# Blocks closed without GpSimd's drain, and the last down projection but one moved between two up halves

**Profiler page.** How to read it: one execution, slowest core, us unless ns; L and a number is a source line. 1 busy time by engine, 2 the same in 40 slices (tenths; PEclk the granted TensorE clock), 3 DMA queues, 4 the chain that set the end, 5 groups by cost and what they waited for, 6 DMA issues and landing times. The chain is left out here.

```text
span 1080.1 us, 17889 instructions
## 1 busy us (share of the span) xinstructions
PE 971.3 (90%) x6268; PEld 823.2 (76%) x6269; DVE 610.3 (57%) x1272; ACT 487.0 (45%) x731; POOL 275.0 (25%) x260
## 2 busy tenths in 40 slices
PE   5899989989999999876787799889998899999994
PEld 3687878868888888554676678767785799999994
DVE  5586859952223213679798899747675522222221
ACT  2544432121111111687675778264452556565650
POOL 3000000033444442160015110300000344444442
PEclk8899999999999999889999899979999999999998
DMA  5600022015667564002000010044114323232331
GB/s 142 209 6 21 21 92 67 20 57 153 199 171 216 166 165 97 1 1 78 1 1 2 1 39 2 2 163 179 40 40 145 99 46 49 49 49 49 49 44 20
DMA packets 67814, 79.67 MB, mean 74 GB/s; under 512 B 12656, under 2 KB 52171, under 8 KB 67755
## 3 DMA queue, kind: packets, MB, share of 16 engines
q1 hardware_dynamic: 54123, 60.27, 17.0%
q0 software_dynamic: 13632, 18.62, 10.2%
HBM read 60.73 MB, written 17.83 MB: 73 GB/s over the span
## 5 line engine op out<-in xcount | busy, mean ns | idle before, releaser
L2981 PEld LDWEIGHTS ps<-room,xn_sb 128*128 128x128 f32 x1248 | 145.5, 192 | 2.7 <-issue 0.8
L2981 PE MATMUL ps<-room,xn_sb 128*128 128x128 f32 x1248 | 146.1, 275 | 0.6 <-issue 0.6
L269 POOL TENSOR_TENSOR norm_vec<-norm_vec,powers 128x4 f32<-128x4 f32 (+3 forms) x27 | 28.8, 1067 | 376.0 <-DVE norm_vec L263 375.1
L3048 ACT ACTIVATE xn_sb<-w_L_ffn_w 128x1024 f32 x78 | 82.3, 1059 | 20.7 <-DVE f_te L3145 10.8
L2934 POOL DMA_INDIRECT out_x<-f_yo,f_give x39 | 62.0, 1589 | 111.0 <-DVE f_yo L3177 107.9
L3171 DVE TENSOR_TENSOR room<-room,ps 128x512 f32<-128x512 f32 x39 | 26.8, 687 | 111.3 <-PE ps L2981 111.3
L2287 PE MATMUL ps<-b_room,room 128*128 128x256 f32 x384 | 85.6, 380 | 3.7 <-DVE room L2677 1.6
L2677 DVE TENSOR_TENSOR room<-room,ps 128x1024 f32<-128x1024 f32 x24 | 29.3, 1219 | 104.0 <-issue 83.8
L2287 PEld LDWEIGHTS ps<-b_room,room 128*128 128x128 f32 x384 | 72.6, 190 | 14.1 <-issue 1.8
L430 PE MATMUL ps<-a_vblk,a_pT 128*128 128x51 f32 (+1 forms) x640 | 77.0, 277 | 0.0
L2493 ACT ACTIVATE room<-ps 128x1024 f32<-128x1024 f32 x24 | 24.5, 1023 | 115.8 <-PE ps L2267 115.8
(11 more groups left out here) (388 smaller groups left out, 2049.3 us busy)
## 6 DMA issues: line engine op xcount, KB each, us to landing
w_L_ffn_w<-in_L_ffn_w SPq DMA_DIRECT2D x24, 512.0 KB, 8.9
b_room<-in_L_ffn_Wg SPq DMA_DIRECT2D x16, 512.0 KB
b_room<-in_L_ffn_Wu SPq DMA_DIRECT2D x16, 512.0 KB
b_room<-in_L_ffn_Wd SPq DMA_DIRECT2D x16, 512.0 KB, 6.3
xn_rows<-xn_sb SPq DMA_DIRECT2D x8, 512.0 KB, 2.9
x_sb<-in_x SPq DMA_DIRECT2D x4, 512.0 KB, 6.5
xn_sb<-in_L_ffn_w SPq DMA_DIRECT2D x2, 1024.0 KB, 7.6
x_sb<-acc_rows SPq DMA_DIRECT2D x4, 512.0 KB, 5.6
```

The source lines that it names most:

```text
L2981: m = pe.matmul(ps[:, banks[p], f * P:(f + 1) * P], wb[p][:, n, i, f * P:(f + 1) * P], xsT[p][:, i * P:(i + 1) * P], start=(i == 0), stop= ...
L3048: act.activation(wb[p][:, n, :, :], w[:, e, :, :], ACT.Copy).then_inc(w_sb, 1)
```

**Old kernel.**

| what | value |
|---|---|
| time, median of 3 runs | 1079.58 us |
| span of the profiled execution | 1080.1 us |
| TensorE busy | 971.3 us, 90% |
| VectorE busy | 610.3 us, 57% |
| ScalarE busy | 487.0 us, 45% |
| GpSimd busy | 275.0 us, 25% |
| last store issued by GpSimd, start | 1069.73 us |

**Computes.**

```python
def _L3_ffn_ref(hidden_states, wg, w1, w3, w2):
    TOP_K = 2
    ...
    router_logits = x @ wg.T
    probs = jax.nn.softmax(router_logits, axis=-1)
    topk_w, topk_idx = jax.lax.top_k(probs, TOP_K)
    topk_w = topk_w / jnp.sum(topk_w, axis=-1, keepdims=True)
    expert_w = jnp.sum(jax.nn.one_hot(topk_idx, E, dtype=x.dtype) * topk_w[..., None], axis=1)
    h1 = jnp.einsum('th,eih->tei', x, w1)
    h3 = jnp.einsum('th,eih->tei', x, w3)
    y = jnp.einsum('tei,ehi->teh', jax.nn.silu(h1) * h3, w2)
    out = jnp.einsum('te,teh->th', expert_w, y)
...
x = x + jnp.tanh(g_xattn[3]) * _L3_xattn_ref(_layernorm(x), ctx_1024, ctx_1024, ...)
x = x + jnp.tanh(g_ffn[3]) * _L3_ffn_ref(_layernorm(x), ...)
```

**Patch.** All seven blocks are opened with a flag that leaves out GpSimd's drain at their closing. In the top-2 block TensorE projects tile 37 down between the two up halves of tile 38, where it came after both; VectorE gives tile 37 back before it forms the hidden rows of tile 38, where it came after.

```diff
-    with nc.Block() as block:
+    with nc.Block(no_gpsimd_drain=True) as block:
```

(the same in load, multihead, align_and_ternary, expert_choice_ffn, top2_ffn and clear_semaphores), and in top2_ffn:

```diff
-                def tile(j, p, before, there, between=None):
+                def tile(j, p, before, there, between=None, early=False):
 
                     pe.wait_ge(xt_sb, j + 1)
                     pe.wait_ge(silu, j + 1)
                     up(j, p, 0, UP1, h1_ps)
                     if between is not None:
                         between()
+                    if early:
+                        down(j - 1, 1 - p, expert_of(j - 1))
                     pe.wait_ge(h_sb, j + 1)
                     up(j, p, 1, UP3, up_ps)
...
                 tile(NTILE - 2, 1, True, None)
-                tile(NTILE - 1, 0, True, None)
+                tile(NTILE - 1, 0, False, None, early=True)
                 down(NTILE - 1, 0, expert_of(NTILE - 1))
...
                 tile(NTILE - 2, 1, True, False)
-                tile(NTILE - 1, 0, True, False)
+                give_back(NTILE - 2, 1)
+                hidden(NTILE - 1, 0)
                 give_back(NTILE - 1, 0)
```

**Estimate beforehand.** The prediction took GpSimd's last drain and the chain of waiting stores at the end to lie on the path: 6.4 + 0.7 = 7.1 us off 1079.6, so 1072.5 us, range 1070.8 to 1076.0 us.

**Effect.** Faster: a run takes 0.75% less time than it did.

| what | before | changed |
|---|---|---|
| time, median | 1079.95 us (16 runs, 1077.92 to 1089.88) | 1072.72 us (16 runs, 1071.01 to 1079.02) |
| ratio, 95% interval | | 0.9925 [0.9908, 0.9942] |
| span of the profiled execution | 1080.1 us | 1071.8 us |
| start of the last store | 1069.73 us | 1067.55 us |
| from there to the end of the span | 10.37 us | 4.25 us |

The changed kernel is faster by 0.58 to 0.92 per cent; the medians differ by 7.2 us.

A forecast was written before the change was run, and what follows sets the result against it.

The forecast's parts named there:

- the drain costs 6.4 us at the end: Closing of the last block: GpSimd's drain runs after all transfers landed, nothing else beside it; dropping it gains 6.4 us.
- the other drains cost nothing: Closings of the other six blocks: expert-choice waits for TensorE until 582.5 us, five close by another engine or load queue; no gain.
- its work does not come back later: Kernel end: no later wait replaces the drain; otherwise only 0.7 us is left, 1078.9 us, no change (the same: 0.11).
- an undrained queue does not stall: Last stage: the slower case was one stall of 15.2 us less some 2.5 us slack, about 1085 us (slower: 0.04).
- the projection moved forward is worth 0.7 us: Last two tiles: tile 37's scaling starts earlier, but stores follow each other at 4.61 us, so 0.7 us gained, not 1.9.
- second term: The order of the last two tiles, with tile 37 projected one up half earlier: 0.7 us of the forecast gain.

**Why the prediction was right, and where a step was not.**

**The main cause.** The kernel got faster because GpSimd no longer drains at the end of the last block. That drain took 6.43 us, from 1073.4 to 1079.8 us, after every transfer had landed and every other engine was through; without it the time from the last store's start to the end of the span fell from 10.37 to 4.25 us, and that from its landing to the end from 6.85 to 0.42 us. With the drain removed in the last block alone the kernel took 1075.53 us against 1081.73 us for the kernel before (ratio 0.9950 [0.9925, 0.9975]); with it removed in the six other blocks alone, 1081.93 us (1.0006 [0.9979, 1.0033]).

**That the drain costs 6.4 us at the end: right.** The tail lost 6.1 to 6.3 us in all three profiles without it. The forecast took from the profile that nothing ran beside this drain, which is what made its whole length a gain.

**That the other drains cost nothing: right within what can be measured.** The 15.2 us drain of the expert-choice block looks the larger, but TensorE's own work and drain ended at 582.5 us, 2 us behind it, and the block closed at 582.6 us with it and at 582.7 us without it. The drains of load, the two attentions and the align-and-ternary block ended 3.8 to 5.5 us before another engine's, and the one that was last in its block took 0.05 us. With the drain removed in the six blocks no change was measured, though a gain below 2.3 us is not excluded by the times alone.

**That its work does not come back later: right.** Inside the span nothing took its place: the closing instructions follow the last landing within 0.4 us. Outside neither: the device time is 1.7 to 1.9 us longer than the span of its own execution with the drain and without it (in the changed kernel 1073.49 us for a span of 1071.8 us, in the one with the last drain kept and the six others removed 1079.56 us for 1077.7 us).

**That an undrained queue does not stall: right.** The 39 stores of the last stage have the same 1.59 us median on GpSimd as before. The one difference seen is in the kernel with the six other drains removed and the last kept: its last drain took 6.84 us instead of 6.43. That this is work left over from the undrained transfers is not shown.

**That the projection moved forward is worth 0.7 us: not borne out.** This term was the one that missed. GpSimd issues a tile's store only when the store before it has landed; tile 37 was to be ready 1.9 us earlier, of which this chain of stores was to let 0.7 us through. The term took tile 36's store as starting on time, 1.51 us into the last tile, and 4.61 us from store to store after it. The interval held there (4.62 us twice; with only the order changed it was 4.62 and 4.28 us). But the store of tile 35 took 5.45 us to land instead of the 3.8 us median, so that of 36 started 2.58 us into the last tile, and the last store came 0.4 us later than in the profile before, counted from the same point. With only the order changed, the store of 35 took 5.14 us, the last store came 11.17 us into the last tile against 11.42 us before, and the time was 0.9992 [0.9964, 1.0019] of the kernel before. The old order could take a late store: in the kernel with the drain removed in the last block alone, that of tile 35 landed after 4.7 us and tile 36's store was 0.3 us late, yet the last store came after 11.23 us, because tile 37 was ready later anyhow. The new order has tile 37 waiting for that landing, so lateness goes straight through to the end.

What held that store up can be seen: one transfer of 16 KB on the instruction queue runs beside it in all six traces, and the store landed 1.0 to 1.2 us after the end of that transfer each time. With the old order the transfer started 1.83 to 2.21 us after the store and the store landed after 3.94 to 4.70 us; with the new order, 2.61 and 2.65 us, and 5.45 and 5.14 us. The forecast had no term for it. Whether the new order moves that transfer or the two traces met it by chance is open. The times cannot decide on this term, as their interval holds a gain of 0.7 us as well as none.

**The sum.** 7.1 us were forecast and the medians moved by 7.2 us. In the traces 6.1 to 6.4 of it are the drain; in the timed runs the last drain alone gave 6.2 us between the medians, with an interval from 2.7 to 8.1 us. The remaining microsecond is not shown: the kernel with all drains removed and the old order took 1076.42 us (0.9945 [0.9917, 0.9974]), an interval that overlaps with that of the whole change (0.9925 [0.9908, 0.9942]). That the sum came within 0.1 us is in part luck, and no evidence for its second term.

**What to carry to other kernels.**

Look at what each engine does behind the last landing: an instruction there counts in full, however little it is of the busy time, while a longer one of the same kind in the middle may be hidden behind another engine. Before speeding up what feeds a chain of stores that wait for each other, look at the interval from store to store: the input can only come early by as much as that chain is idle, here an estimated 0.7 us (a step of 5.30 us between the stores of tiles 36 and 37, less the 4.61 us that a store takes when it waits for the one before) of the 1.8 us by which tile 37 was ready earlier. That idle time also takes up a late landing, and it is gone when the input comes early. And test the removed drain and the reordering apart, as here the drain carried the gain that can be measured.

**What was not expected of the hardware.**

- The drain of GpSimd took 6.43 us though each transfer had been waited for, the same 6432 ns in the kernel before and in that with only the order changed. In blocks in which GpSimd issued no transfer its drain took 0.05 to 1.6 us, and in the expert-choice block it ended 5.3 us after GpSimd's last computation (575.2 to 580.5 us). With 64 more undrained transfers ahead of the 78 it took 0.41 us more, in the one profile of that kernel. What it does in that time the traces do not show.
- One transfer of 16 KB on the instruction queue, 1.0 to 1.7 us long, ran beside a store of the last stage in all six traces. That store was the slowest of its 39 each time, with 3.94 to 5.45 us to its landing against a median of 3.8 us, and landed 1.0 to 1.2 us after the end of the 16 KB transfer. In the two traces with the new order the next store waited for that landing.
- The granted clock of a stage (its mean, as a share of full speed) with the same work moves between executions: the last attention took 133.0 us at 0.97 in two profiles (all drains removed, old and new order), 138.0 to 138.1 us at 0.94 in three that kept them (outside the last block), and 136.3 us at 0.95 with the six others removed. That looks like an effect of the drains, but the align-and-ternary stage took 107.9 us at 0.94 and 0.92, 109.8 and 109.9 at 0.89, and 114.0 and 114.1 at 0.85, in a pattern of its own, and the timed runs with the six drains removed show no gain. TensorE was granted less where it stood idle longer at the end: 0.80 over the last 21.8 us before and 0.91 over the last 16.1 us after, with 7.5 us of work in each; the traces show its clock fall from 2.4 to 1.2 GHz at 1071.2 and 1069.0 us, behind its last matmul. The Trainium skill, page "TensorE: Matmul & The Clock Gate", section "What's actually happening", has the same sense: the throttled state is the default and activity releases it.
